# Shared expert with its weights stationary, its tokens moving in two halves, its down sums in PSUM, and routed rows added by one fused operation each

## The edit

The shared expert now has its weights as the stationary operand and 512 tokens (4 tiles) as the moving one, so gate, up and activation come out with the inner width on partitions, and nothing is transposed. Each half of the tokens goes through all four chunks: tiles 0 to 3 before the slots, tiles 4 to 7 after them. The down products of four chunks accumulate in four PSUM banks and are added to X once. All four shared chunks are therefore fetched and split for each half; chunks 2 and 3 of the first half go to raw buffers 2 and 3 ahead of the routing. The routed rows are no longer weighted by ScalarE and summed by GpSimd: VectorE adds each to X with one fused multiply and add. GpSimd's gathers and its last two splits are interleaved.

```diff
-        back_rows = (CTX[:, :, :], PT[:, :, :, :].rearrange("p a b n -> p (a b) n"))
+        XNT_rows = XNT[:, :].rearrange("p a h t -> p a (h t)")
+
+        def back_row(c, t):
+
+            if c == 0:
+                return CTX[:, t, :]
+            return XN[:, t, :] if t < 4 else XNT_rows[:, t - 4, :]
+
+        TH2, A22 = [Osb[:, v].rearrange("p a n -> p (a n)") for v in range(2)]
+        Ah2, Al2 = [x[:, :].rearrange("p v h t -> p v (h t)") for x in (SXh, SXl)]
...
-        LATE = 2
-        WEIGHTS = SLOT_TILES + LATE
+        HALF_TILES = PAIRS // 2
+        WEIGHTS = SLOT_TILES + CHUNKS
...
+            sp.wait_ge(c_exp, UNITS * PAIRS)
+            for r in (2, 3):
+                w = io["w_all"][EXPERTS + r]
+                sp.dma_start(raw_gu(r), w[:, 0:W_GU]).then_inc(ld_gu[r], 16)
+                sp.dma_start(raw_dn(r), w[:, W_GU:W_COLS]).then_inc(ld_dn[r], 16)
...
+            gp.wait_ge(r_whg, split(None, -2))
+            gp.tensor_tensor(Wl[:, 0, 0:W_GU], raw_gu(2), Wh[:, 0, 0:W_GU].bitcast(F32),
+                             op=ALU.subtract).then_inc(r_wlg, 1)
...
             gp.wait_ge(g_chain, WEIGHED + SLOT_STEP)
             for t in range(PAIRS):
                 for c in range(TOP_K):
                     gp.indirect_dma_start(xs_rows, bass.IndirectOffsetOnAxis(slot[:, c, t:t + 1], 0), XNall[:, t, :],
                                           None).then_inc(dispatched, 16)
+                if t == 1:
+                    gp.wait_ge(r_whg, split(None, -1))
+                    gp.tensor_tensor(Wl[:, 1, 0:W_GU], raw_gu(3), Wh[:, 1, 0:W_GU].bitcast(F32),
+                                     op=ALU.subtract).then_inc(r_wlg, 1)
...
+            def gather(t):
+                for c in range(TOP_K):
+                    gp.indirect_dma_start(back_row(c, t), None, ys_rows,
+                                          bass.IndirectOffsetOnAxis(slot[:, c, t:t + 1], 0)).then_inc(returned[t], 16)
+
+            split_gu(None, 0)
+            with gp.Fori(0, SLOT_TILES // RAW) as i:
+                for s in range(1, 1 + RAW):
                     split_gu(i, s)
-            for s in range(WEIGHTS // RAW * RAW, WEIGHTS):
+            for s in range(1 + SLOT_TILES // RAW * RAW, SLOT_TILES + 2):
                 split_gu(None, s)
             for r in range(RAW):
                 gp.wait_ge(st_y[r], 16 * ((SLOT_TILES + RAW - 1 - r) // RAW))
-            gp.wait_ge(r_wlg, WEIGHTS)
-            gp.wait_ge(r_wld, WEIGHTS)
-            for t in range(PAIRS):
-                for c in range(TOP_K):
-                    gp.indirect_dma_start(back_rows[c][:, t, :], None, ys_rows,
-                                          bass.IndirectOffsetOnAxis(slot[:, c, t:t + 1], 0)).then_inc(returned[t], 16)
-            for t in range(PAIRS):
-                gp.wait_ge(d_weighted, TOP_K * (t + 1))
-                gp.tensor_tensor(back_rows[0][:, t, :], back_rows[0][:, t, :], back_rows[1][:, t, :],
-                                 op=ALU.add).then_inc(d_both, 1)
+            for t in range(2):
+                gather(t)
+            split_gu(None, SLOT_TILES + 2)
+            for t in range(2, 6):
+                gather(t)
+            split_gu(None, SLOT_TILES + 3)
+            for t in range(6, PAIRS):
+                gather(t)
...
+            def tanh_of(k, q):
+                g = CHUNKS * k + q
+                act.wait_ge(d_g, g + 1)
+                if q:
+                    act.wait_ge(d_act, g)
+                act.activation(TH2, bank((q + k) % 2), ACT.Tanh, scale=0.5).then_inc(d_th, 1)
+
+            def act_high(k, q):
+                g = CHUNKS * k + q
+                act.wait_ge(d_act, g + 1)
+                if q >= 2:
+                    act.wait_ge(d_down, (CHUNKS - 1) * k + q - 1)
+                act.activation(Ah2[:, (q + k) % 2, :], A22, ACT.Copy).then_inc(d_ah, 1)
...
+            tanh_of(0, 0)
+            gu_high(None, -2)
+            act_high(0, 0)
+            tanh_of(0, 1)
+            gu_high(None, -1)
+            act_high(0, 1)
+            for q in range(2, CHUNKS):
+                tanh_of(0, q)
+                act_high(0, q)
+                gu_high(None, q - 2)
             slots_high(None, 0)
             run_slots(act, slot_step)
-            shared(1)
+            for q in range(CHUNKS):
+                tanh_of(1, q)
+                act_high(1, q)
+                if q < 2:
+                    gu_high(None, SLOT_TILES + 2 + q)
...
+            def add_routed(t):
+                dve.wait_ge(returned[t], 16 * TOP_K)
+                dve.wait_ge(d_y, HALF_TILES)
+                for c in range(TOP_K):
+                    if c:
+                        dve.wait_ge(d_both, t + 1)
+                    last = dve.scalar_tensor_tensor(X[:, t, :], back_row(c, t), topw[:, t, c:c + 1], X[:, t, :], ALU.mult,
+                                                    ALU.add)
+                    last.then_inc((d_both, d_sum if t < HALF_TILES else d_routed)[c], 1)
+            def activated(k, q):
+                g = CHUNKS * k + q
+                dve.wait_ge(d_th, g + 1)
+                dve.scalar_tensor_tensor(TH2, TH2, 1.0, bank((q + k) % 2), ALU.add, ALU.mult).then_inc(d_a1, 1)
+                dve.wait_ge(d_a1, g + 1)
+                dve.wait_ge(d_u, g + 1)
+                if q:
+                    dve.wait_ge(d_ah, g)
+                    dve.wait_ge(d_al, g)
+                dve.tensor_tensor(A22, bank(2 + (q + k) % 2), TH2, op=ALU.mult).then_inc(d_act, 1)
+            def act_low(k, q):
+                g = CHUNKS * k + q
+                dve.wait_ge(d_ah, g + 1)
+                dve.tensor_tensor(Al2[:, (q + k) % 2, :], A22, Ah2[:, (q + k) % 2, :].bitcast(F32),
+                                  op=ALU.subtract).then_inc(d_al, 1)
+            def add_shared(k, t):
+                tile_ = HALF_TILES * k + t
+                dve.wait_ge(d_acc, tile_ + 1)
+                if k:
+                    dve.wait_ge(d_routed, t + 1)
+                dve.scalar_tensor_tensor(X[:, tile_, :], bank(4 + t), 0.5, X[:, tile_, :], ALU.mult,
+                                         ALU.add).then_inc(d_sum if k else d_y, 1)
...
+            activated(0, 0)
             dve.wait_ge(g_rank, 1)
...
-            shared(0)
+            act_low(0, 0)
+            activated(0, 1)
+            act_low(0, 1)
+            split_down(None, -2)
+            activated(0, 2)
+            act_low(0, 2)
+            split_down(None, -1)
+            activated(0, 3)
+            act_low(0, 3)
+            split_down(None, 0)
+            for t in range(HALF_TILES):
+                add_shared(0, t)
             slots_low(None, 0)
             run_slots(dve, slot_step)
-            shared(1)
-            add_routed(PAIRS - 1)
+            for q in range(CHUNKS):
+                activated(1, q)
+                act_low(1, q)
+                if q in (1, 2):
+                    split_down(None, SLOT_TILES + 1 + q)
+                    for t in range(3) if q == 1 else range(3, PAIRS):
+                        add_routed(t)
+            for t in range(HALF_TILES):
+                add_shared(1, t)
...
+            def gate_up(k, q):
+                g, v = CHUNKS * k + q, (q + k) % 2
+                if k:
+                    pe.wait_ge(r_wlg, split(None, SLOT_TILES + q))
+                elif q < 2:
+                    pe.wait_ge(d_wl, q + 1)
                 else:
...
+                    pe.wait_ge(r_wlg, split(None, q - CHUNKS))
+                if q >= 2:
+                    pe.wait_ge(d_act, g - 1)
+                tokens = slice(HALF_TILES * k, HALF_TILES * (k + 1))
+                for part, done in enumerate((d_g, d_u)):
+                    out = bank(2 * part + v).rearrange("p (a n) -> p a n", a=HALF_TILES)
+                    for h in range(HC):
+                        w = slice((2 * h + part) * INTER, (2 * h + part + 1) * INTER)
+                        last = three(out, Wh[:, v, w], Wl[:, v, w], XNTh[:, tokens, h, :], XNTl[:, tokens, h, :], h == 0,
+                                     h == HC - 1)
+                    last.then_inc(done, 1)
+            def down(k, q):
+                g, v = CHUNKS * k + q, (q + k) % 2
+                pe.wait_ge(d_al, g + 1)
+                if k:
+                    pe.wait_ge(r_wld, split(None, SLOT_TILES + q))
+                elif q < 2:
+                    pe.wait_ge(d_wl, q + 1)
+                else:
+                    pe.wait_ge(r_wld, split(None, q - CHUNKS))
+                w = slice(W_GU, W_COLS)
+                for t in range(HALF_TILES):
+                    last = three(bank(4 + t), Ah2[:, v, t * P:(t + 1) * P], Al2[:, v, t * P:(t + 1) * P], Wh[:, v, w],
+                                 Wl[:, v, w], q == 0, q == CHUNKS - 1)
+                    if q == CHUNKS - 1:
+                        last.then_inc(d_acc, 1)
+                if q < CHUNKS - 1:
+                    last.then_inc(d_down, 1)
             pe.wait_ge(g_l, PAIRS)
...
```

(137 more changed lines are left out.)

## The computation

```python
gu_s = x2 @ shared_w_gate_up.T
g_s, u_s = jnp.split(gu_s, 2, axis=-1)
shared_out = jax.nn.silu(g_s) * u_s @ shared_w_down.T
probs = jax.nn.softmax(x2 @ gate_w.T, axis=-1)
topk_vals, topk_idx = jax.lax.top_k(probs, TOP_K)
...
gu = jnp.einsum('th,eih->eti', x2, w_gate_up)
g, u = jnp.split(gu, 2, axis=-1)
out_e = jnp.einsum('eti,ehi->eth', jax.nn.silu(g) * u, w_down)
moe_out = jnp.einsum('eth,te->th', out_e, combine)
return (moe_out + shared_out).reshape(orig_shape)
```

## The kernel as it stood

| what | us |
|---|---|
| median of three runs | 599.68 |
| span of the profiled execution | 596.6 |
| TensorE busy over the span | 523.2 (88%) |
| VectorE, ScalarE, GpSimd busy | 383.0, 279.5, 199.6 |
| shared expert's first matmul | 384.5 |
| dispatch: first and last of 16 issues | 397.1, 416.4 (landing 2.7 later) |
| first and last routed gate and up product's matmul | 437.4, 547.3 |
| gathers: first and last of 16 issues | 555.2, 574.0 (landing 3.7 later) |
| DMA rate in 420 to 440, 440 to 460, 460 to 540 | 246, 265, 360 GB/s |
| 128x512 on VectorE from PSUM; copy on ScalarE | 0.69; 0.60 |

### Its profile

How to read it: one execution, slowest core, us unless ns; L and a number is a source line. 1 busy time by engine, 2 the same in 40 slices (tenths; PEclk the granted TensorE clock), 3 DMA queues, 4 the chain that set the end, 5 groups by cost and what they waited for, 6 DMA issues and landing times.

```text
span 596.6 us, 10929 instructions
## 1 busy us (share of the span) xinstructions
PE 523.2 (88%) x3510; PEld 452.5 (76%) x3510; DVE 383.0 (64%) x855; ACT 279.5 (47%) x618; POOL 199.6 (33%) x170
## 2 busy tenths in 40 slices
PE   0799999999988789999999987959978888887996
PEld 0599999999965667888878866959956777775895
DVE  4566877777667245555555565565667777777567
ACT  0466666566733145334343332301256666666163
POOL 3200000000420441333113204327156666666583
PEclk9999999999999799999999997579999999999899
DMA  6910000002960000000000000026849999995543
GB/s 179 374 61 2 1 0 0 0 0 67 380 259 0 0 2 1 1 1 0 0 0 0 0 2 1 0 67 234 294 125 347 363 356 362 358 358 219 173 145 142
DMA packets 32332, 72.69 MB, mean 122 GB/s; under 512 B 5168, under 2 KB 5680, under 8 KB 31920
## 3 DMA queue, kind: packets, MB, share of 16 engines
q1 hardware_dynamic: 23984, 55.64, 26.0%
q0 software_dynamic: 2560, 8.39, 4.3%
q10 hardware_dynamic: 5760, 8.30, 3.8%
HBM read 49.51 MB, written 22.81 MB: 121 GB/s over the span
## 4 chain that ended last, share of the span: by engine, by line
PE 71%; DVE 12%; issue 8%; ACT 6%; DMA 1%; DVEq 0%; SPq 0%; ACTq 0%
PE banks L1231 9%; PE banks L1176 9%; PE banks L1178 8%; PE banks L1177 8%; PE banks L1350 5%; PE banks L1220 5%; PE banks L1383 4%; DVE Wh L1140 3%; PE banks L1371 3%; ACT SXh L695 3%; PE banks L1213 3%; PE banks L1214 2%; PE banks L1537 2%; PE banks L1447 2%; PE banks L1363 2%
## 5 line engine op out<-in xcount | busy, mean ns | idle before, releaser
L1231 PEld LDWEIGHTS banks<-Vs,PT 128*128 128x128 f32 x512 | 66.8, 191 | 4.9
L535 ACT ACTIVATE Pb<-banks,neg_max 128x512 f32<-128x512 f32 x64 | 44.1, 688 | 51.5 <-DVE neg_max L813 51.5
L1231 PE MATMUL banks<-Vs,PT 128*128 128x64 f32 x512 | 63.9, 268 | 0.0
L813 DVE TENSOR_REDUCE neg_max<-banks 128x1 f32<-128x512 f32 x64 | 43.9, 687 | 23.0 <-PE banks L1214 23.0
L480 POOL TENSOR_TENSOR Wl<-Pb,Wh 128x1024 fp32r<-128x1024 f32 x17 | 40.6, 2389 | 34.5 <-ACT Wh L691 34.5
L621 ACT ACTIVATE PT<-banks 128x512 f32<-128x512 f32 x32 | 19.1, 597 | 67.9 <-PE banks L1371 67.7
L443 POOL TENSOR_TENSOR XNTh<-KTh,block_mask 128x512 fp32r<-128x512 f32 x16 | 16.7, 1043 | 86.5 <-DVE KTl L932 86.5
L480 POOL TENSOR_TENSOR Wl<-PT,Wh 128x1024 fp32r<-128x1024 f32 x16 | 38.7, 2420 | 20.4 <-ACT Wh L691 20.4
L1176 PE MATMUL banks<-Wh,XNTh 128*128 128x256 f32 x128 | 38.3, 299 | 1.9 <-DVE Wl L1142 1.2
L367 POOL TENSOR_SCALAR var_eps<-mean_var 128x4 f32<-128x4 f32 x8 | 2.0, 256 | 113.0 <-DVE mean_var L759 113.0
L1220 PE MATMUL banks<-ident,Pb 128*128 128x128 f32 x256 | 38.5, 273 | 0.0
(11 more groups left out here) (211 smaller groups left out, 1521.4 us busy)
## 6 DMA issues: line engine op xcount, KB each, us to landing
Pb<-in_w_all SPq DMA_DIRECT2D x17, 512.0 KB, 5.6
xs<-zeros SPq DMA_DIRECT2D x8, 1024.0 KB, 14.6
PT<-in_w_all SPq DMA_DIRECT2D x16, 512.0 KB, 5.5
ys<-CTX ACTq DMA_DIRECT2D x31, 256.0 KB, 4.9
Pb<-in_w_all SPq DMA_DIRECT2D x17, 256.0 KB, 4.3
Pb<-xs SPq DMA_DIRECT2D x16, 256.0 KB, 5.7
PT<-in_w_all SPq DMA_DIRECT2D x16, 256.0 KB, 4.5
PT<-xs SPq DMA_DIRECT2D x15, 256.0 KB, 5.6
```

Of the source, the lines that this page charges most:

```text
L535: act.activation(Pb[:, j % 2, 0, :], bank(j % 2), ACT.Exp, bias=neg_max[:, j % 4:j % 4 + 1], accum_out=sums[:, p % 2, 2 * tc + b:2 * tc + ...
L813: dve.tensor_reduce(neg_max[:, j % 4:j % 4 + 1], bank(j % 2), AX.X, ALU.max, negate=True).then_inc(a_max, 1)
L1231: last = pe.matmul(bank(4 + u)[:, tc * P + 64 * b:tc * P + 64 * b + 64], PT[:, j % 2, 0, sc * P:(sc + 1) * P], Vs[:, u, sc, half[b]], star ...
```

## Measured

Change in run time: +0.7%.

The kernel takes 602.72 us (median of five, 602.32 to 605.01) against 599.63 before (five runs, 598.81 to 599.95): a ratio of 1.007, 95% interval 1.0048 to 1.0092. That is slower by 3.1 us between the medians, and by 4.2 us by the ratio, whose interval is 2.9 to 5.5 us. The experiments ran in later sessions, in which the kernel before took 598.4 us and the changed kernel wasn't run again, so kernels are compared by their ratios to the kernel before, where 0.001 is 0.6 us.

The account below looks back on a forecast made before the run. It took TensorE's streaming of the shared expert and, at the end, GpSimd's sixteen gathers to set the time before. The steps through both halves ended near 598 against 596.6: +1.5 us, so 601.2 us, between 595.5 and 606.

Parts of the forecast that it names:

- The end was forecast 1.5 us later than before in the trace, at 598: End of the kernel: after chunk 3's work on VectorE and the last store, near 598 against 596.6; sum +1.5 us.
- Ranks 6 to 7 us later, dispatch landing near 429, TensorE through at about 429 too: First half: 48 matmuls of 512 columns precede the ranks, not 36 of 256; dispatch, one split inside, lands 9 to 10 us later.
- First slot at about 436: End of the first half: slot 0 starts at about 436, against 437.4 before.
- Slots ending where they did or 1 us earlier: Slots between the halves: they end where they did, perhaps 1 us earlier, though the prefetch starts late.
- The late prefetch: Transfers during the slots: the prefetch starts late, but transfers had gaps there, so the slots' end isn't put later.
- First gather 4.5 us later: Second half: a chunk's gate and up, about 5.2 us, precedes the last slot's down product; first gather near 559.
- Last gather near 583, landed near 586.5: GpSimd, second half: issues take 20 us plus two splits, 4.8 us; the last starts near 583, lands near 586.5.
- 11.5 us behind the last landing (586.5 to 598): Chunk 3 after the last routed rows: adds 1.4 us, activation 1.4, parts 1.3, down 2.6, add 0.7, store 3.1, plus waits.
- A clock that falls in TensorE's waits: Second half: a TensorE clock that falls in its waits adds up to 2.6 us.
- The strongest way to faster, slots that end 4 us sooner: Slots, started sooner and held by no transfer, end 4 us earlier: 597 us; faster overall had chance 0.33.

## Review

### Why the prediction was right, and which of its steps missed

The main cause of the loss (602.72 us against 599.63, ratio 1.007): the change lightens TensorE, which set the end before, and puts work ahead of the small results that the routed rows wait for. The path of these rows (ranks, dispatch, 31 slots, gathers on GpSimd, last adds) ends last now, and it became longer in two places. In the first half, the gate and up products of two whole chunks of the shared expert stand ahead of the ranks, so the ranks come 7.0 us later. With the ranks behind one chunk only, the kernel takes 598.33 us, 4.2 less than the changed one. In the second half, one more chunk's gate and up product stands ahead of the last slot's down product, and two weight splits of 2.36 us stand between the gathers on GpSimd. With the down product put first it takes 600.85 us (ratio 1.0037), and 598.40 us when unused matmuls also keep TensorE's clock up; with the two splits cut to 64 of 1,024 columns, which leaves out part of the computation, 598.48 us. Each of these three is worth about 4 us by the ratios (known to some 2 us), as much as the whole loss. Together they are worth more than the loss, so the change also gains, but no run isolates where. With three orders put right (ranks, down product, last routed rows) the kernel takes 590.57 us (four runs, ratio 0.9885, 0.984 to 0.9931), 7.8 us below the kernel before on the same chip. The new layout with its work in another order is therefore faster than the old one, and the order is what hid it.

The time came closer than the steps. The end was forecast 1.5 us later than before in the trace, at 598; it came at 600.7, 2.7 us behind the forecast, while the medians differ by only 3.1 us where the two traces differ by 4.1. The last gather was 2.9 us later than forecast and landed 0.7 us more slowly, and the work behind it was 0.9 us shorter, so misses offset each other too.

Point by point:

- Ranks 6 to 7 us later, dispatch landing near 429, TensorE through at about 429 too: the ranks came 7.0 us later (390.93 to 397.91), the first rows were fetched at 428.95, and TensorE's last matmul of the half began at 429.25. Right.
- First slot at about 436: it started at 437.48. The step missed by 1.5 us. ScalarE rounds slot 1's weights ahead of slot 0's rows, and those weights are fetched only behind slot 0's rows: in the chain, 4.44 us of DMA and 1.06 of ScalarE stand there.
- Slots ending where they did or 1 us earlier: this is the step that failed most. The last slot's activation was transposed 1.2 us later (549.61 to 550.80). The late prefetch did catch up, as argued: the DMA rate from 440 to 460 us rose from 265 to 326 GB/s. But from first matmul to last transpose the slots took 113.3 us instead of 112.2. The first slot accounts for that: its first activation was transposed 3.91 us behind its first matmul instead of 2.69, and from there to the last slot's it is 109.4 us, where it was 109.5. Its 12 gate and up matmuls took 2.70 us instead of 1.51. TensorE had waited 4.57 us ahead of this slot's first transposes, and from 435 to 440 us the granted clock was 0.50, which is 1.2 GHz, where before it was 1.00. No run holds the clock up there, so that the clock is the cause is read from the trace and not tried. Whatever their pace, a late dispatch reaches the gathers undiminished: with the ranks behind one chunk only, 6.7 us earlier, first fetch and first gather both came 5.5 us earlier.
- First gather 4.5 us later for the product put ahead of the last slot's down product: it came 10.2 us behind the last slot's transpose instead of 5.6, so 4.6. Right.
- Last gather near 583, landed near 586.5: it was issued at 585.87 and landed by 590.1. Of the 3 us, 2.0 were the late first gather, and the issues themselves, splits included, took 24.9 us instead of 24. Its landing took 4.2 us instead of 3.5.
- 11.5 us behind the last landing (586.5 to 598), in which chunk 3 waits for the last routed rows: 10.6 us (590.1 to 600.7). Right in kind, and 0.9 us too long, as the down product took 3.0 us instead of 2.6, the store 2.5 instead of 3.1, and there were almost no waits between; with these rows added behind chunk 3's activation, the kernel took 599.72 us, 2.7 less.
- A clock that falls in TensorE's waits and costs up to 2.6 us in the second half, named but not in the sum: in the changed kernel the granted clock fell to 0.86 and 0.83 between 570 and 590, behind waits of 2.9 us for split weights, but was back for the last down product, so in this half it lay off the path; what it cost was in the first slot, above. It cost 2.4 us when the last slot's down product was put first. There the wait ahead of the last product was 4.4 us, the clock stood at 0.50, and 18 unused matmuls in that wait took those 2.4 us away. The Trainium skill, TensorE: Matmul & The Clock Gate, Part 1, says that the throttled 1.2 GHz is the default and that activity releases it; the traces agree, 0.50 behind the idle wait and 1.00 with it filled.
- The strongest way to faster, slots that end 4 us sooner: it needs a dispatch that isn't late. With the ranks behind one chunk only the gathers did start 5.5 us sooner than in the changed kernel, but no sooner than in the kernel before (555.49 against 555.19), and with 598.33 us, ratio 1.000 (0.9969 to 1.003), the kernel was no faster than before.

What stays open: no run takes the fused add of the routed rows back by itself. It takes 0.75 us per row tile on VectorE, twice per tile, where ScalarE, GpSimd and VectorE shared the work before, and its price or gain alone wasn't tried. Nor was the transposed layout by itself.

### What to carry to other kernels

When a change moves or lengthens blocks of work on a busy engine, look first at what small result another engine waits for behind them: here a 1.7 us count of ranks and a 0.7 us last product each gated a long serial queue on GpSimd, and moving them ahead of one block of about 5 us was worth 4 us each, the second only with the clock held up. Follow the queue to the end: once the busy engine has slack, the gathers' issue time, and whatever is put between them, counts almost one for one (3.9 us of split work left out gave 3.6 in the trace and 4.0 in the time). And where an engine's wait grows, check the granted clock of the work behind it before you judge a reordering by its first measurement.

### What the runs showed of the hardware

- Behind a wait of 4.4 us on TensorE the granted clock of the next 12 matmuls of 512 columns was halved (1.00 to 0.50), and they took 5.5 us instead of 3.0. With waits of 2.61, 1.58 and 0.21 us ahead of the same product it went at 2.4 GHz throughout. With one of 2.18 us, in the run with the ranks behind one chunk only, the clock was full for five matmuls, fell in the sixth and was 1.2 GHz for the other six, after the wait was over: a wait can be paid for behind itself. The changed kernel shows it twice more: behind waits of 2.95 and 2.89 us the matmuls slow down about 0.6 and 1.3 us after the wait's end, for about eight matmuls each. So in these traces the length of the wait alone doesn't say what follows.
- VectorE's cast of 128x512 from SBUF takes 0.43 us, and 3.08 us while GpSimd splits a chunk beside it (565.82 to 568.90, against GpSimd's 566.27 to 568.62), and 3.02 us beside the next split. With the two splits cut to 64 of 1,024 columns the same two casts took 0.66 and 0.54 us. The Trainium skill, GPSIMD Engine Reference, Specifications, says that GpSimd's SBUF interfaces are shared with VectorE and that some of VectorE's instructions contend with it; the trace agrees. In the kernel before the longest was 1.40 us, where the cast met the last 1.1 us of a split and ended 0.3 us behind it, as the long ones do here.
- Issuing a gather takes GpSimd 0.95 us, and 0.30 more until the next one. In the kernel before all but the first took 0.95 to 0.96, though VectorE was busy for 6.0 of the 10 us from 560 beside them; in the changed kernel half of them took 1.07 to 1.45, each beside a cast, a low part or an add of VectorE with no operand in PSUM. Whether that is the reason wasn't tried, and one that met such an add took 0.95 (574.12). Sixteen took 18.8 us from first to last before, and 20.2 after, splits not counted.
